# Attention loop: ScalarE copies the first turned group of a slot ahead of the next slot's exponential

### What does this kernel compute?

```python
# x: (16, 64, 256), cond: (16, 1601, 256), 16 heads of 16
q = w8a8_linear(layernorm(x), wq, bq)            # per batch and head
k = cond @ wk.T + bk
v = cond @ wv.T + bv
scores = einsum('bhnd,bhld->bhnl', q, k) / 4 + mask
attn = softmax(scores, axis=-1)
o = einsum('bhnl,bhld->bhnd', attn, v)
x = x + w8a8_linear(o, wo, bo)
```

### What does the change do?

In ScalarE's program for a slot with an early exponential, the copy of turned group 0 is issued ahead of the next slot's exponential instead of behind it. The last 8 slots (n >= ENDS) keep the old order, and slots with j == 3 are as they were.

```diff
                         early = j != 3 and not (last and u + 1 >= SLOTS)
                         late = j == 3 and not (last and u + 1 >= SLOTS)
-                        if early:
+                        if early and n >= ENDS:
                             exp(i, u + 1)
                         turned_out(i, u, 0 if n < ENDS else 2)
+                        if early and n < ENDS:
+                            exp(i, u + 1)
                         if project:
                             keys_high(act, 4 * (h % 2) + j, 9 + n, bank_v[u % 2])
```

### What did one profiled run look like?

How to read it: one execution, slowest core, us unless ns; L and a number is a source line. 1 busy time by engine, 2 the same in 40 slices (tenths; PEclk the granted TensorE clock), 3 DMA queues, 4 the chain that set the end, 5 groups by cost and what they waited for, 6 DMA issues and landing times. The chain is left out here.

```text
span 1071.8 us, 30223 instructions
## 1 busy us (share of the span) xinstructions
PE 1030.9 (96%) x11810; PEld 904.5 (84%) x11810; DVE 692.3 (65%) x1843; ACT 626.7 (58%) x1230; POOL 396.0 (37%) x424
## 2 busy tenths in 40 slices
PE   6999999999999999999999999998898899999998
PEld 5788898988888898898988889897576778888886
DVE  5767666667666667766767576667567456555555
ACT  4677767776776777677677677667323332222222
POOL 5432515334261432515325152301335425444441
PEclk9999999999999999999999999999998799999999
DMA  7321303123030321303023030202200024333431
GB/s 209 101 63 34 94 2 94 29 72 80 17 99 2 94 68 33 94 3 98 24 72 84 17 93 17 55 2 74 64 2 2 1 49 126 103 103 115 123 105 59
DMA packets 37776, 69.00 MB, mean 64 GB/s; under 512 B 4864, under 2 KB 29184, under 8 KB 37648
## 3 DMA queue, kind: packets, MB, share of 16 engines
q1 hardware_dynamic: 37648, 67.23, 22.9%
HBM read 66.11 MB, written 1.11 MB: 63 GB/s over the span
## 5 line engine op out<-in xcount | busy, mean ns | idle before, releaser
L957 DVE CUSTOM_DVE_ANT_0 probs<-scores,mask 128x384 f32<-128x384 f32 (+1 forms) x384 | 200.1, 571 | 111.6 <-PE attn_out L589 58.0
L618 PE MATMUL turned<-ident_f,probs 128*128 128x128 f32 (+1 forms) x1632 | 229.7, 278 | 6.0 <-DVE probs_t L971 3.3
L826 ACT ACTIVATE probs<-probs,neg_max 128x1601 f32<-128x1601 f32 x128 | 208.2, 1627 | 0.1
L618 PEld LDWEIGHTS turned<-ident_f,probs 128*128 128x128 f32 (+1 forms) x1632 | 179.0, 140 | 19.1 <-DVE probs_t L971 7.3
L835 ACT ACTIVATE probs_t<-turned 128x512 f32<-128x512 f32 (+1 forms) x353 | 155.3, 474 | 16.2 <-PE turned L618 15.3
L1370 PE MATMUL turned<-x_high,wgu_parts 128*128 128x512 f32 x400 | 128.1, 402 | 0.9 <-POOL x_low L1679 0.6
L515 POOL TENSOR_TENSOR out_masked<-out_copied,group 128x512 f32<-128x512 f32 x32 | 33.3, 1041 | 234.5 <-ACT out_copied L842 234.5
L215 POOL TENSOR_TENSOR ctx_parts<-ctx_raw,ctx_parts 128x768 fp32r<-128x768 f32 x64 | 115.3, 1802 | 12.1 <-ACT ctx_parts L889 7.2
L971 DVE COPY probs_t<-turned 128x512 f32<-128x512 f32 x151 | 103.2, 688 | 13.6 <-PE turned L618 9.9
L1637 ACT ACTIVATE acts_high<-gated 128x512 fp32r<-128x512 f32 x50 | 31.6, 632 | 112.0 <-DVE gated L1526 103.2
L1370 PEld LDWEIGHTS turned<-x_high,wgu_parts 128*128 128x128 f32 x400 | 73.4, 193 | 14.9 <-POOL x_low L1679 0.7
(11 more groups left out here) (250 smaller groups left out, 1997.9 us busy)
## 6 DMA issues: line engine op xcount, KB each, us to landing
ctx_raw<-in_ctx_t SPq DMA_DIRECT2D x48, 384.0 KB, 3.7
mask<-in_mask SPq DMA_DIRECT2D x32, 400.2 KB, 6.3
ctx_raw<-in_ctx_t SPq DMA_DIRECT2D x16, 450.0 KB, 3.8
wgu<-in_w_gu SPq DMA_DIRECT2D x25, 256.0 KB, 3.9
combine_rows<-combine_rows SPq DMA_DIRECT2D x20, 256.0 KB, 3.8
wdn<-in_w_dn SPq DMA_DIRECT2D x25, 128.0 KB, 3.9
combine_rows<-combine_rows SPq DMA_DIRECT2D x4, 448.0 KB, 3.9
combine_rows<-combine_rows SPq DMA_DIRECT2D x4, 384.0 KB, 3.7
```

The costliest lines, as they stand in the source:

```text
L618: mm = pe.transpose(bank[0:rows, q * P:(q + 1) * P], sm[(u // 4) % 2][u % 4][:, lt * P:lt * P + rows], ident_f[:, :])
L826: act.activation(sm[m][j][:, :], sm[m][j][:, :], ACT.Exp, bias=nmin[:, m, j:j + 1], scale=-1.0, accum_out=sums[ii % 2][s][:, 4 * m + j:4 * ...
L957: dve.tensor_tensor_reduce(out=sm[m][j][:, CO[c]:CO[c] + CH[c]], in0=bank_4[j][:, 0:CH[c]], in1=mk[s][:, CO[c]:CO[c] + CH[c]], scale=-1.0, ...
```

### How long did it take before?

| | before |
|---|---|
| time, median of 3 runs | 1075.96 us (1072.32 to 1075.99) |
| profiled execution, its own time | 1073.59 us |
| span of the profiled execution | 1071.8 us |
| TensorE matmul (PE) busy | 1030.9 us, 96% |
| TensorE weight load (PEld) busy | 904.5 us, 84% |
| VectorE (DVE) busy | 692.3 us, 65% |
| ScalarE (ACT) busy | 626.7 us, 58% |
| GpSimd (POOL) busy | 396.0 us, 37% |
| exponentials (L826) | 128 in 208.2 us, 1627 ns each |
| copies of turned groups by ScalarE (L835) | 353 in 155.3 us |

### What was predicted before the run?

TensorE, busy for 96% of the span, was taken to bound the attention loop. Fourteen first slots losing 0.39 us each, 5.5 us with nothing regained, led to 1081.2 us expected, range 1076.5 to 1083.5.

### Did it help?

About level: a run takes 0.5% more time than it did.

The changed kernel takes 1080.09 us (median of 17 runs, 1076.66 to 1081.86) against 1075.22 us before (median of 17 runs): ratio 1.005, 95% interval [1.0038, 1.0062]. The medians are 4.9 us apart, and the interval stands for 4.1 to 6.7 us. The busy times hardly moved; ScalarE's grew by 10 us, since the copy of the pv result no longer overlaps with an exponential that follows at once (before, the two overlapped by 0.11 us in a slot). What changed is where TensorE waits.

What follows compares the result with a forecast made beforehand.

Steps and rivals of the forecast that it cites:

- 14 first slots of a batch that lose 0.39 us each: Attention loop, first slots without values: high keys, low keys and the waiting multiply come 0.39 us later; 5.5 us, about 0.5%.
- Copy and exponential take the same time in either order: ScalarE, first slot of a batch: the pair takes 2.09 us either way, but begins at 313.70 with the copy first.
- Slots that also project values lose nothing: TensorE has over 1 us of other work between keys and multiply there, so neither shift should reach it.
- The turns of group 2 give nothing back: The freed bank lets them come earlier, but no time is regained, since the same multiply still waits for the keys.
- The stated way to no slowdown: Second batches: the front's matmuls before the multiply cover the shift; only seven slots lose 0.39 us, giving 1078.7 us.

### Why was the prediction right?

The prediction said 1081.2 us, from 14 first slots of a batch that lose 0.39 us each, 5.5 us in all (added to the 1075.96 us that it started from, this gives 1081.5; the forecast stands a little lower). Measured were 1080.09 us, 1.005 [1.0038, 1.0062] times the time before. The mechanism and the size of its term were both right.

- **The main cause, shown.** In the first slot of each batch, ScalarE runs the exponential later, the high keys behind it later, and so VectorE's low keys, for which TensorE's multiply of the turned probabilities by the values waits. All 14 first slots with such a multiply took 0.38 to 0.40 us longer, 5.43 us in all, against the 5.5 us of the sum. The multiply's idle time rose from 0.27 to 0.66 us in a tile's first batch and from none to 0.44 us in its second (in two tiles from 0.16 to 0.55); TensorE's waits there rose from 2.2 to 7.9 us over the attention loop. With the new order in the first slots alone the kernel took 1.0041 [1.0028, 1.0055] times the time before, and with the old order in the first slots alone 0.9989 [0.9974, 1.0004]. With the order of before and the high keys of these slots made later by cutting them into twelve pieces, the multiply's wait grew by 1.66 us, as much as they were late (1.67 us).
- **Where the 0.39 us comes from.** Copy and exponential take the same time in either order, but the copy can't start until the first group is turned. With the copy first, ScalarE stands idle for 0.28 us ahead of it; with the exponential first that time was filled. The other 0.11 us is the overlap that the exponential had with the copy of the pv result just before it: it started 0.17 us after that copy, which takes 0.28 us. The change put a wait on another engine ahead of the work that had nothing to wait for.
- **Slots that also project values lose nothing, as predicted.** There TensorE has other work between the keys and the multiply. Their high keys come later too, for example 322.28 - 319.48 = 2.80 us after the turns instead of 320.10 - 317.71 = 2.39 us. But their low keys still end 0.69 us ahead of the multiply, which shows no new wait there, and with the new order kept in them alone the kernel was as fast as before.
- **The turns of group 2 give nothing back, but not for the reason given.** These turns need the bank that the copy of group 0 frees. The prediction took them to come earlier and their gain to be lost at the multiply. They didn't come earlier: in a batch's first slot they start 315.82 - 313.00 = 2.82 us after the first turns before and 317.19 - 314.38 = 2.81 us after. The trace of before had put 14 gaps of 0.25 us ahead of their weight loads down to the copy of group 0; in the changed kernel, with that copy over 1 us earlier, the same 3.5 us in 14 gaps are there, put down to issue. So that copy did not hold them up, and this step was wrong without touching the sum.
- **The stated way to no slowdown was wrong.** It had the matmuls that precede the multiply in a tile's second batch (0.4 us for two short turns of quantized rows, the front's and the queries') cover the shift, so that only seven slots would lose. They fill TensorE's time, but the low keys already ended just 0.15 us ahead of the multiply there, so nothing was left to cover. From the first turns of such a slot to those of the next took 364.20 - 359.49 = 4.71 us before and 366.37 - 361.27 = 5.10 us after, 0.39 us more, as much as in the first batch (317.71 - 313.00 = 4.71 us to 319.48 - 314.38 = 5.10 us).
- **The releaser in the trace was no proof here either.** After the change the trace named ScalarE's copies of groups 2 and 3 as what ended the multiply's wait. With the high keys of the first slots moved ahead of the exponential as well (1076.9 us), the multiply started 0.65 us before those copies and without idle time, so it waits for the keys. The Trainium skill, "Perfetto Trace Analysis", Optimization Strategy, says that for a gap one should look for the semaphores waited on and that it may make sense to check the source for the dataflow. This case agrees: the program has the multiply wait for the low keys of its own slot and for no copy of that slot, and the run confirmed it.

### What carries over to other kernels?

On an engine that works in order, of two independent instructions the one whose input is ready should go first: putting the waiting one ahead moves its wait in front of everything behind it (here ScalarE stood idle for 0.28 us with an exponential ready to start). To price such a swap, follow what stands behind the pair to the slot with the least slack, here the slot without the filling work of the others, and count only those slots. When two possible releasers end within a tenth of a microsecond, read the program's waits, or move one of them.

### What did the runs show of the hardware?

With the high keys of the first slots cut into twelve pieces, twelve ScalarE copies of 32 columns from PSUM took 2.25 us, where one of 384 columns took 0.58. The next instruction of ScalarE started 2.03 us after the first piece (326.50 to 328.53), so a piece took a step of 0.17 us, as much as the 128-column copy of the pv result in the kernel before (313.14 to 313.31). The Trainium skill, "Advanced Engine Details and Errata", The Read-Write Bubble, says that memory latency is exposed as a bubble between ScalarE instructions, not within one; that fits these numbers.

TensorE's clock in the same run (1105.48 us against 1075.65 us), with 1.93 us of waiting before 329.61; columns are stretch and length, PE busy (instructions), granted clock, DMA share and GB/s:

```profile
324.00:326.90 2.90, 2.90 (x38) 1.00 0.17 22
329.60:331.15 1.55, 1.54 (x32) 0.50 0.00 0
```

Behind that wait the clock was at its lower level, 1.2 instead of 2.4 GHz, and the multiply's 24 matmuls took 1.51 us instead of 0.86. Five of the 14 long waits of the run, of 1.83 or 1.93 us, were followed by such slow stretches, and there the first slot and the next took 13.4 to 13.6 us together instead of the 12.0 us of the other nine places, some 7.5 us in all. So a wait of 1.9 us can cost more than its length. The same fall shows once in the attention loop of the changed kernel's profiled execution, with TensorE busy right before it, from 526.48 to 528.73 us with matmuls of 32 and of 8 columns:

```profile
525.50:528.70 3.20, 3.20 (x39) 1.00 0.00 0
528.70:530.20 1.50, 1.50 (x36) 0.54 0.00 0
530.20:532.30 2.10, 2.10 (x19) 0.52 0.00 0
532.30:535.00 2.70, 2.70 (x22) 1.00 0.03 6
```

It makes that execution's span some 1.6 us longer: from the multiply of a first batch's first slot to that of the second batch's it is 551.86 - 503.37 = 48.49 us there, and 365.51 - 318.62 = 46.89 us in an undisturbed tile. What brought it about is open: the same matmuls stand at 434.09 us of that execution without a fall behind them, and with the new order in the first slots alone, with the same waits of the multiply, the attention loop of the profiled execution shows no such stretch.
